# A reordering in the last two sublayers of an eight-sublayer transformer block: one down product ahead of one group of transposes, one centring ahead of one residual sum

### What is the reference?

```python
x = x + jnp.tanh(g_ffn[2])   * _L2_ffn_ref(_layernorm(x), ...)      # FP4 feed-forward: its down product is "down2"
x = x + jnp.tanh(g_xattn[3]) * _L3_xattn_ref(_layernorm(x), ctx, Wq, bq, Wk, bk, Wv, bv)   # "s3", "p3", "out3"
x = x + jnp.tanh(g_ffn[3])   * _L3_ffn_ref(_layernorm(x), ...)      # last: "gate_up3" ... "down3"

def _L3_xattn_ref(texto, imagen, Wq, bq, Wk, bk, Wv, bv):
    q, k, v = texto @ Wq + bq, imagen @ Wk + bk, imagen @ Wv + bv
    attn = softmax(einsum('bqd,bkd->bqk', q, k) / sqrt(128))
    return einsum('bqk,bkd->bqd', attn, v)

def _L3_ffn_ref(x, router, experts_gate, experts_up, experts_down, shared_gate, shared_up, shared_down):
    shared_out = (silu(x @ shared_gate) * (x @ shared_up)) @ shared_down      # width 128
    coef = ...   # softmax over 8 experts, the two largest kept
    gate, up = einsum('th,ehd->etd', x, experts_gate), einsum('th,ehd->etd', x, experts_up)   # 8 experts of width 64
    expert_out = einsum('etd,edh->eth', silu(gate) * up, experts_down)
    return einsum('eth,te->th', expert_out, coef) + shared_out
```

### What does the change do?

Two edits of the order of steps; no instruction is added or taken away, and no size changes.

- Before, both halves' `add_down2` and `stats` came first, then both `center`, then both `norm` (the variance handed to GpSimd), then the transposes. Now the first half's `center` and `norm` stand ahead of the second half's `add_down2`.
- Before, all four `turn_f3` groups came ahead of both `down3`. Now `down3` of the first half stands between the second half's shared transposes and its expert transposes. The PSUM banks, handed out in the order of the list, swap between these two.

```diff
@@ order_of_steps @@
-    o += both("abs_h") + both("gate2") + both("turn_h") + both("down2") + added("add_down2", "a3")
-
-    o += normed("a3") + both("s3") + both("p3") + both("turn_p3") + both("weight3") + both("out3") + added("add_out3", "f3")
+    o += both("abs_h") + both("gate2") + both("turn_h") + both("down2") + [s for j in range(TT) for s in (("add_down2", j), ("stats", ("a3", j)), ("center", ("a3", j)), ("norm", ("a3", j)))]
+
+    o += turn("a3") + both("s3") + both("p3") + both("turn_p3") + both("weight3") + both("out3") + added("add_out3", "f3")
     o += normed("f3") + [("logits3", 0), ("route", "3")]
-    o += both("gate_up3") + [s for j in range(TT) for s in (("ff3", j), ("gated3", j))] + [("turn_f3", (j, part)) for j in range(TT) for part in range(2)]
-    o += both("down3") + both("add_down3")
+    o += both("gate_up3") + [s for j in range(TT) for s in (("ff3", j), ("gated3", j))] + [("turn_f3", (0, 0)), ("turn_f3", (0, 1)), ("turn_f3", (1, 0))]
+    o += [("down3", 0), ("turn_f3", (1, 1)), ("down3", 1)] + both("add_down3")
     return o
```

### What did one profiled run look like?

How to read it: one execution, slowest core, us unless ns; L and a number is a source line. 1 busy time by engine, 2 the same in 40 slices (tenths; PEclk the granted TensorE clock), 3 DMA queues, 4 the chain that set the end, 5 groups by cost and what they waited for, 6 DMA issues and landing times.

```text
span 146.3 us, 2615 instructions; the slowest of 8 cores (144.0 to 146.3 us)
## 1 busy us (share of the span) xinstructions
PE 103.6 (71%) x912; PEld 79.5 (54%) x912; DVE 101.5 (69%) x337; ACT 74.6 (51%) x176; POOL 22.1 (15%) x46
## 2 busy tenths in 40 slices
PE   0155763596999999996299779997257076767953
PEld 0033433374899999993176668876122064354542
DVE  2567988699439595658527989978767965555951
ACT  3269462144996644416758789992023220323540
POOL 7231001011000000001003353341110001203000
PEclk9999998579999999999856999999955555555799
DMA  5799999991000000000000000000000000000001
GB/s 91 158 277 293 331 331 331 308 311 73 0 0 0 4 0 0 0 0 2 0 4 0 4 0 4 0 4 0 2 0 4 0 0 0 2 0 0 0 0 36
DMA packets 3136, 9.42 MB, mean 64 GB/s; under 512 B 484, under 2 KB 1124, under 8 KB 3124
## 3 DMA queue, kind: packets, MB, share of 16 engines
q1 hardware_dynamic: 3124, 9.26, 21.6%
HBM read 9.13 MB, written 0.13 MB: 63 GB/s over the span
## 4 chain that ended last, share of the span: by engine, by line
PE 40%; DVE 28%; ACT 17%; issue 8%; DMA 3%; POOL 2%; SPq 0%; ACTq 0%; DVEq 0%
PE bank L1272 10%; PE bank L1264 10%; PE bank L1157 5%; ACT experts L651 5%; DMA ctx_turned<-ctx_turned_dram 3%; DVE experts L1034 3%; ACT experts L644 3%; PE bank L1143 2%; PE bank L1350 2%; DVE stats L730 2%; PE bank L1145 2%; PE bank L1144 2%; PE bank L1410 2%; POOL rstd L522 1%; PE bank L1375 1%
## 5 line engine op out<-in xcount | busy, mean ns | idle before, releaser
L634 ACT ACTIVATE hidden<-bank,vectors 128x256 f32<-128x256 f32 x32 | 13.0, 479 | 8.6 <-PE bank L1264 8.4
L1157 PE MATMUL bank<-identity,normed 128*128 128x128 f32 x14 | 4.7, 398 | 17.7 <-DVE normed L863 11.1
L1272 PE MATMUL bank<-experts,hidden 128*128 128x128 f32 x128 | 16.4, 279 | 0.0
L1272 PEld LDWEIGHTS bank<-experts,hidden 128*128 128x128 f32 x128 | 16.0, 192 | 0.5
L1264 PE MATMUL bank<-qT_affine,experts 128*128 128x256 f32 x64 | 15.4, 386 | 0.0
L1157 PEld LDWEIGHTS bank<-identity,normed 128*128 128x128 f32 x14 | 2.3, 163 | 20.3 <-issue 6.4
L534 POOL TENSOR_TENSOR experts<-experts 128x512 f16<-128x512 f32 x8 | 9.3, 1159 | 21.9 <-ACT experts L651 21.9
L1264 PEld LDWEIGHTS bank<-qT_affine,experts 128*128 128x128 f32 x64 | 11.6, 190 | 1.4
L876 DVE TENSOR_TENSOR weights_lo<-weights_stage,weights_hi 128x512 f16<-128x512 f32 (+3 forms) x12 | 7.4, 640 | 6.6 <-ACT weights_hi L554 6.6
L522 POOL TENSOR_TENSOR rstd<-var_eps,minus_half 128x2 f32<-128x2 f32 x5 | 3.5, 699 | 53.7 <-DVE var_eps L838 33.4
L1034 DVE TENSOR_TENSOR experts<-experts 128x512 f16<-128x512 f32 x8 | 9.8, 1230 | 2.1 <-ACT experts L651 2.1
(11 more groups left out here) (279 smaller groups left out, 291.5 us busy)
## 6 DMA issues: line engine op xcount, KB each, us to landing
experts<-experts_dram SPq DMA_DIRECT2D x8, 512.0 KB, 13.1
weights_stage<-weights_dram SPq DMA_DIRECT2D x2, 512.0 KB, 7.9
weights_stage<-weights_dram SPq DMA_DIRECT2D x1, 832.0 KB, 21.1
weights_stage<-weights_dram SPq DMA_DIRECT2D x1, 708.0 KB, 18.5
weights_stage<-weights_dram SPq DMA_DIRECT2D x1, 640.0 KB, 20.4
fp_weight_rows<-fp_rows_dram SPq DMA_DIRECT2D x1, 576.0 KB, 17.5
weights_stage<-weights_dram SPq DMA_DIRECT2D x1, 424.0 KB, 6.1
bias_rows<-bias_rows_dram SPq DMA_DIRECT2D x1, 131.2 KB
```

Of the source, the lines that this page charges most:

```text
L634: z = a.activation(HF[:, k % NH, i * T:(i + 1) * T], b[:, i * T:(i + 1) * T], ACT.Gelu, bias=VEC[:, m:m + 1], scale=1.0)
L1157: i = nc.tensor.transpose(b[0:rows, n * P:(n + 1) * P], src, IDENT[:, :])
L1272: mm(col(b, j), HF[:, u, h:h + P], w2(k, m), start=m == 0, stop=False)
```

### What were the times without the change?

| what | value |
|---|---|
| time, median of 3 runs (lowest to highest) | 148.11 us (147.62 to 148.31) |
| the profiled execution's own time | 148.47 us |
| its span, slowest core (core 1); all cores | 146.3 us; 144.0 to 146.3 us |
| PE, DVE, ACT, POOL busy over the span | 71%, 69%, 51%, 15% |
| chain that ended last, by engine | PE 40%, DVE 28%, ACT 17%, issue 8%, DMA 3% |
| granted clock of TensorE, 118 to 133 us | 0.50 in each stretch |
| granted clock, 137.0 to 138.5 / 138.5 to 144.5 us | 0.98 / 1.00 |
| last two residual sums on DVE, start | 142.89 and 144.01 us |
| the two stores, issue to landing | 1.6 us each |

### What did the forecast say?

Both places were taken to lie on the chain that ends last, each hiding work in another engine's gap. The terms summed as 0.37 + 0.37 = 0.74 us, 148.11 - 0.74 = 147.4 us, range 146.8 to 148.1 us.

### Did it help?

New time over old: 0.9961, so close to no change.

| what | before | after |
|---|---|---|
| time, median of 20 runs each, alternating | 148.16 us | 147.49 us |
| ratio to before, 95% interval | | 0.9961 (0.9942 to 0.9980) |
| span of the profiled execution, slowest core | 146.3 us (core 1) | 145.1 us (core 0) |
| range of the eight cores | 144.0 to 146.3 us | 144.2 to 145.1 us |

The kernel is faster by 0.39%, which is 0.58 us of 148.16 (0.30 to 0.86 us), and so inside half a per cent. The prediction was 147.4 us. Seven of the 40 runs, five before and two after, stood some 7 us above the rest, those after with one die at a lower clock; the medians in the table are of all runs (without the seven 147.98 and 147.44 us), and the ratio is of the others.

A forecast was written before the change was run, and what follows sets the result against it.

The forecast's parts named there:

- the tail gives 0.37 us and not the 1.2 us of work moved: Last feed-forward: ten down records fill TensorE's 1.06 us gap; ScalarE's copy and eight expert records remain, ending near 143.6, not 143.97.
- a delay of 0 to 0.1 us: Last feed-forward: the ten down records filling TensorE's gap delay the second half's expert transposes by 0 to 0.1 us.
- the centring gives 0.37 us: Third attention: first centring fits VectorE's 0.39 us idle ahead of the second half's sum; scores start earlier, gaining about 0.37 us.
- the prediction's own start times, 124.54 and 124.15: Third attention: scores start as the second transpose ends, about 124.15 instead of 124.54 us, not waiting for a later copy.
- the stages behind move up whole: Behind the third attention's four score records (2.05 us of TensorE), later stages move up whole, a gain of about 0.37 us.
- The way to a slower end: TensorE's clock rise some 2 us after gate and up products begin: about 149.0 us, held unlikely; 0.08 for slower.

### Why was the prediction right in its time and wrong in one of its two terms?

**The main cause of the measured 0.58 us is the tail of the last feed-forward.** The time from the second half's product with the router's gates to the last residual sum fell from 3.67 to 3.28 us on six of eight cores, by 0.39 us, and to 3.35 us on two. The kernel with only the down product moved took 3.28 or 3.29 us there on all eight cores. Its mean core was faster by 0.37 us (standard errors 0.04 and 0.07), its time by 0.16% (interval 0 to 0.32%, so only just clear of nothing). The kernel with only the centring moved kept 3.67 us and took as long as the old one (ratio 1.0000, 0.9972 to 1.0027).

**That the tail gives 0.37 us and not the 1.2 us of work moved: right, measured 0.39 us.** The prediction said that ten down records (the first half's part of the down product) fill TensorE's idle time ahead of the last transposes, and that behind these the copy of ScalarE becomes the wait. After, the four transposes end, ScalarE copies for 0.60 us, and eight records of the second half follow in 1.17 us. Before, ScalarE's copy was hidden behind the first half's records. Work taken out of a queue is worth what is left of it when the wait beneath it has surfaced: 2.25 us of records (141.74 to 143.99 us on core 1 before) became 0.61 + 0.04 + 1.17 us of copy, issue and records, plus 0.02 us ahead of the copy. The prediction also allowed the transposes a delay of 0 to 0.1 us; its terms give 0.44 us without it and 0.37 us with it. On six cores there was none: they start 0.74 or 0.75 us behind the start of the product with the gates, as before. On cores 1 and 7 they start 0.86 and 0.87 us behind it, as the ten records had to wait for ScalarE's copy of the first half, and the last sum came 0.07 us later than on the other cores.

**That the centring gives 0.37 us: wrong, since it has no one size.** The prediction read it from core 1, which was at half clock, 1.2 GHz, all through that stretch (from VectorE's sum of `x` with the first half's FP4 down product to its sum on the second half's scores of the last attention), and applied it to the kernel. Three of eight cores were so before; the other five had a mean clock of 0.88 to 1.00 in it. With matching clocks the stretch fell from 5.38 to 4.77 us at half clock, by 0.61 us, and from 4.23 to 4.13 us at full clock, by 0.10 us. (The kernel with both edits had 0.93 to 0.98 on its cores nearest to full clock; with the extra products of 128x512 put in before, the same order took 4.13 or 4.14 us on three cores at 1.00.) The reason is seen on VectorE. Before, core 2, at full clock, timeline:

```profile
121.79 0.18 DVE L733 BATCH_NORM_AGGREGATE mean_var<-stats 128x2 f32<-128x6 f32 x1
121.89 0.34 DVE L1081 SCALAR_TENSOR_TENSOR x<-bank,gate_rstd,x 128x128 f32<-128x128 f32 x1
```

After, core 2:

```profile
122.25 0.29 DVE L853 TENSOR_SCALAR normed<-x,mean_var 128x128 f32<-128x128 f32 x1
122.45 0.15 DVE L829 SCALAR_TENSOR_TENSOR tail_var_eps<-mean_var,one_and_four 128x2 f32<-128x2 f32 x1
122.52 0.34 DVE L1081 SCALAR_TENSOR_TENSOR x<-bank,gate_rstd,x 128x128 f32<-128x128 f32 x1
```

At half clock VectorE waited 0.39 us for TensorE ahead of the second sum, and the centring went into that gap. At full clock there was no gap: the second sum started before the first half's mean and variance had left VectorE, 0.81 us after the first sum (121.89 - 121.08). With the centring ahead of it, it starts at 1.20 us (122.52 - 121.32). The centring was merely moved within VectorE's chain, and what is left is that the first half is copied out ahead of the second transpose: the scores start 2.63 us after the first sum instead of 2.66, and the first score sum follows 0.64 us behind their start instead of 0.71. At half clock, too, the term was missed, 0.61 for 0.37 us (the prediction's own start times, 124.54 and 124.15, give 0.39). After, on core 0, the scores start 0.27 us after the start of the second transpose (123.14 - 122.87), ahead of that record's end, and not behind it as the sum had them: 2.82 us after the first sum for 3.29. And their own records end 0.13 us sooner (1.92 for 2.05 us).

**That the stages behind move up whole: wrong on the cores where the clock comes back late.** The order between the last attention's sums and the second product with the gates is the same in all these kernels, and it took 9.35 to 9.61 us where TensorE's clock came back to 2.4 GHz up to 6.9 us after the last attention's second sum, and 9.97 to 10.30 us where it came back 7.1 us or more after it. This held on all cores whose clock showed full level behind the rise, in profiles with and without either edit; before had one such late core of eight (10.29 us), after had four. Then the gate and up products are still at half clock, and VectorE waits for ScalarE and this for TensorE. After, core 0:

```profile
137.16 0.69 ACT L692 ACTIVATE experts<-bank,tail_rstd 128x512 f32<-128x512 f32 x1 [0.91 <-PE bank L1145]
...
137.88 0.69 DVE L1108 SCALAR_TENSOR_TENSOR hidden<-experts,bank 128x512 f32<-128x512 f32 x1 [0.66 <-ACT experts L692]
```

Among the cores that were at half clock all through, the old order had its clock back 6.2 to 6.4 us after that sum and took 9.54 to 9.60 us; with the centring moved it was 7.1 us (9.97) and 7.8 us (10.30), since the work was earlier and the rise was not. So the two cores on which the centring gained 0.61 us gave back about 0.4 and 0.7 us. The Trainium skill, "TensorE: Matmul & The Clock Gate", section "What's actually happening", says that the activity monitor's timing is free-running and doesn't start anew with the kernel; the traces agree, in that on the five cores at half clock all through the stretch of the centring, three without the centring moved and two with it, the rise kept its distance of 30.7 us from the first fall of the clock while the work between had become shorter.

**The way to a slower end, a rise of the clock that comes late relative to the products, was the right mechanism and the wrong size.** It was held for unlikely, and priced at 149.0 us, 1.6 us above the forecast, for a rise some 2 us late. It was there before the change, on core 5. With the rise 8.5 us after the last attention's second sum, instead of 5.6 to 6.4, the stretch took 10.29 us for 9.54 to 9.60, and in none of these kernels more than 10.30. So it costs about 0.75 us at most. It took from the centring's worth without turning the sum.

**That the time came out near is in part luck**: the measured gain is 0.58 us for a forecast 0.74, or 0.39 + about 0.2 us against 0.37 + 0.37 us. In the centring's share errors of both signs met: 0.61 us on some cores, 0.10 us on others, and up to 0.7 us given back behind. The 0.2 us is the mean over cores and runs with the centring alone; for the slowest core, which makes the time, no gain of it could be measured (145.75 against 145.76 us, standard errors 0.19 and 0.05). Open is whether the centring itself makes late cores more frequent: five of sixteen cores in the two kernels with it and without extra products had full clock for only a part of the last attention and then half clock until about 136 us or later, one of sixteen in the two without it. These cores aren't independent draws, and no run was made to settle it.

### What carries over to other kernels?

When work is moved into an idle gap of an engine, price it by the wait that surfaces in its place, here a copy and the rest of the records, not by the work moved. Before a term is sized from one core's timeline, look at the granted clock of every core in that stretch: a gap ahead of VectorE that exists only while TensorE is at half clock is worth 0.61 us on one core and 0.10 us on its neighbour. And the slowest core of eight is a mix of clock histories, so a gain on the mean core need not show in the time.

### What did the runs show of the hardware that was not expected?

With 18 extra products of 128x512 put ahead of the FP4 transposes on all cores, a third level of granted clock, 0.81, appeared on two cores of each die (0, 1, 4 and 5) and the tail took 4.21 instead of 3.67 us there. The kernel was slower by 0.43% (0.23 to 0.64%). How much of that is due to the level of 0.81 is not shown: core 2, which did not have it, fell back to 0.50 within the tail and took 5.31 us for it. The Trainium skill, "TensorE: Matmul & The Clock Gate", section "Seeing it yourself", tells of a peak-current limit at 13/16 of the clock, for a whole die, when three of its cores run dense products; the level agrees (0.81). But here it did not take the whole die: only two cores of a die showed it, 0 and 1 and also 4 and 5 in the old order, 2 and 3 in the changed one, while the others of the same die showed 1.00 or 0.50 in the same stretches.
